# Opening stage of a graph and expert network, by chunks of tokens, with the sums' zero fill behind the edges' first loads

## The chip, the cores and the metric

One core of one Trainium2 chip. The metric is the device time of one launch in microseconds, lower is better. A core has five engines that run their own streams of instructions: TensorE (PE), VectorE (DVE), ScalarE (ACT), GpSimd (POOL) and SyncE (SP, which here only starts transfers), and 16 DMA engines that serve the queues of SP, ACT and POOL.

## The reference

Eight layers over 2500 tokens of width 256 (float32), each with a residual: graph layers and mixtures of experts by turns. Only the first one matters here:

```python
def _layernorm(x, axis=-1, eps=1e-05):
    m = jnp.mean(x, axis=axis, keepdims=True)
    v = jnp.var(x, axis=axis, keepdims=True)
    return (x - m) / jnp.sqrt(v + eps)
...
    msg = jax.nn.relu(x[src] + edge_attr @ We + be)
    agg = jax.ops.segment_sum(msg, dst, num_segments=N)
    h = (1.0 + GIN_EPS) * x + agg
...
x = x + _L0_gnn_ref(_layernorm(x, axis=-1), edge_index, edge_attr_64, L0_gnn_We, L0_gnn_be, ...)
```

There are 42500 edges; `src` and `dst` name tokens. A later expert layer has a graph of its own with 131072 edges.

## The kernel before

Tokens lie as 125 partitions by 20 tiles (`P, T = 125, 20`), 256 columns each, in `X`. The kernel is a chain of stages; at the end of each, `stage_end` makes PE, ACT, VectorE and SP wait for each other (L170 to L179). POOL is not part of that: it runs one long stream of its own through the edges stage and waits on semaphores alone.

**Opening stage** (`setup_sp`, `setup_dve`, and on ACT only `stats_act`). SP's queue loads all of x, then constants, the bias row `L0_gnn_be`, the edges' ends (`SRCI`, `DSTI`) and those of the later graph (`S2I`, `D2I`). `spread` (L183) makes two DMAs of each such transfer, of 112 and 13 partitions. Then SP writes zeros to the two tables `sums` in device memory (2500 + 128 rows of 257 floats each), into which the edges' messages are added later. VectorE waits for all loads (L357), prepares the edges' keys (L360 to L371), takes the statistics of x (`bn_stats` per tile, then small steps over 20 columns, a square root on ACT, a reciprocal; L278), makes `XN = (x - mean) * rstd` in two passes over all tiles and `x_table = XN + be` in a third (L375 to L377). SP stores `x_table` to device memory and waits for the landing (L346 to L348). VectorE meanwhile prepares the keys of the later graph (L380 to L385).

**Edges stage** (`edges_*`). The edges are taken in 340 blocks of 125, four blocks to a group, 85 groups. For each block POOL gathers the rows of `x_table` by `SRCI` (L670), eight blocks ahead; PE adds to them the product of the edge features, which SP loads a group ahead (L424), and `WE` (L503, L510); ACT takes the relu (L557); PE sums rows of equal `dst` (L488); ACT copies the sums out (L560), and POOL adds them to one of the two tables `sums`, even blocks to one and odd ones to the other, by an accumulating scatter (L682), which waits for the one two blocks before. VectorE finds which edges of a block share a `dst` (L582 to L604), and counts pairs of tokens (L461 on PE, L469 on VectorE). From group 13 on POOL also adds counts of pairs to the table `pairs1` (L642), three in four blocks. SP has the tables of pairs (25 MB each) filled with zeros between its loads of features: five DMAs of 1 MB after every second group for `pairs1`, in the first five rounds, and two per round for `pairs2` in the next 25 (L433).

What SP issues stands in one queue in the order of its code.

## Time and profile before

| | us |
|---|---|
| median of 3 runs | 6421.23 |
| lowest, highest | 6410.73, 6425.58 |
| the profiled execution, its own time | 6456.31 |
| its span (first to last instruction) | 6454.5 |
| VectorE busy in the span | 3631.2 (56%) |
| POOL busy | 3154.2 (49%) |
| PE busy | 5210.1 (81%) |
| first instruction of the edges stage on VectorE | 64.35 |

The profile is one execution, taken by the hardware profiler; times of its rows are counted from the first instruction. DVE is VectorE, SPq is SP's sequencer that issues DMAs, "L187" is line 187 of the kernel (there the helper `spread`, so that loads, stores and fills share that line and are told apart by their names). A duration of a DMA's row at SPq is that of its issue, not of its transfer.

### The profile page before, as it was taken

The page shows a single profiled execution, that of the slowest core. Times are in us where ns is not written, and L with a number is a line of the kernel's source. Part 1 is how long each engine was busy: PE and PEld are TensorE (multiplying, and loading weights), DVE is VectorE, ACT ScalarE, POOL GpSimd, SP SyncE. Part 2 cuts the span into 40 slices and gives each one's busy share as a digit, 9 for nine tenths or more (in the row PEclk, how much of TensorE's full clock was granted, in tenths as well). Part 3 has the DMA queues.
Part 4 walks back from the last instruction along what each step waited for, and adds up shares of the span by engine and source line. Part 5 has one row for each costly group of instructions (what it writes and reads, how often), then busy time and mean ns, then how long its engine had stood idle before and what let it go on. Part 6 is the DMA issues. An engine that isn't in the chain of part 4 may idle for free.

```text
span 6454.5 us, 83449 instructions
## 1 busy us (share of the span) xinstructions
PE 5210.1 (81%) x25972; PEld 3278.9 (51%) x25972; DVE 3631.2 (56%) x7555; ACT 1666.4 (26%) x2745; POOL 3154.2 (49%) x2148
## 2 busy tenths in 40 slices
PE   4777677678599998999658889776657999999889
PEld 3555555566455576557556666771113333222356
DVE  6777777687611212121224511679996998677732
ACT  1111111111222201220122221236761003555521
POOL 2577777788888877787768777002220000000000
PEclk9887887788789988999887889899997999999889
DMA  6765566644555587559798866964441001222100
GB/s 171 175 119 109 110 111 112 102 66 64 66 17 18 7 101 65 15 7 112 78 186 89 82 43 49 182 129 131 112 114 44 28 28 38 73 76 76 54 17 26
DMA packets 537607, 515.98 MB, mean 80 GB/s; under 512 B 262861, under 2 KB 494230, under 8 KB 531390
## 3 DMA queue, kind: packets, MB, share of 16 engines
q1 hardware_dynamic: 275694, 422.98, 30.3%
q0 software_dynamic: 261696, 90.13, 23.5%
q8 instruction: 133, 2.18, 0.2%
q14 instruction: 84, 0.69, 0.1%
HBM read 359.18 MB, written 153.71 MB: 79 GB/s over the span
## 4 chain that ended last, share of the span: by engine, by line
PE 47%; DVE 12%; SPq 6%; issue 5%; DMA 3%; ACT 1%; DVEq 0%; POOL 0%; ACTq 0%; POOLq 0%
SPq L187 6%; PE PS L909 6%; PE PS L881 6%; PE PS L2087 6%; PE PS L1926 5%; PE PS L1270 4%; PE PS L892 4%; DVE MXS L1967 3%; DVE WORK L1810 3%; PE PS L1565 3%; PE PS L1061 2%; PE PS L1050 2%; PE PS L245 2%; PE PS L1947 2%; PE PS L1252 1%
## 5 line engine op out<-in xcount | busy, mean ns | idle before, releaser
L642 POOL DMA_INDIRECT pairs<-PAIR_CNT,PAIR_IDX x1364 | 2154.2, 1579 | 570.4 <-issue 436.9
L469 DVE SCALAR_TENSOR_TENSOR XT<-PS,ROWS,XT 128x512 f32<-128x512 f32 (+1 forms) x1364 | 938.2, 745 | 146.1 <-PE PS L461 135.6
L999 DVE SCALAR_TENSOR_TENSOR X<-PS,G,X 125x256 f32<-125x256 f32 x440 | 192.9, 480 | 828.7 <-PE PS L909 768.2
L682 POOL DMA_INDIRECT sums<-WORK,ROWS x340 | 529.3, 1557 | 263.0 <-issue 200.6
L2156 DVE SCALAR_TENSOR_TENSOR WORK<-WORK 125x1000 f32<-125x1000 f32 x400 | 462.3, 1197 | 200.5 <-ACT WORK L2126 196.5
L1926 PE MATMUL PS<-ROWS 32*125 32x500 f32 x3200 | 454.6, 638 | 60.7 <-DVE X L2148 31.8
L1967 DVE TENSOR_REDUCE MXS<-PS 125x4 f32<-125x2000 f32 x200 | 438.8, 2236 | 41.2 <-PE PS L1947 37.2
L2126 ACT ACTIVATE WORK<-PS 125x1000 f32<-125x1000 f32 x400 | 380.0, 1002 | 287.2 <-PE PS L2075 287.2
L510 PE MATMUL PS<-WORK,IDENT 125*125 125x256 f32 x680 | 258.6, 468 | 241.5 <-DMA WORK<-x_table,WORK 241.2
L461 PEld LDWEIGHTS PS<-IDENT,ROWS 128*128 128x128 f32 (+1 forms) x2728 | 433.4, 226 | 29.4 <-issue 0.7
L1800 POOL TENSOR_TENSOR WORK<-WORK,ROWS 125x500 f32<-125x500 f32 x100 | 126.1, 1261 | 651.5 <-ACT WORK L1772 651.5
L461 PE MATMUL PS<-IDENT,ROWS 128*128 128x128 f32 (+1 forms) x2728 | 433.3, 311 | 0.0
L670 POOL DMA_INDIRECT WORK<-x_table,WORK x340 | 344.4, 1013 | 168.1 <-issue 91.1
L909 PE MATMUL PS<-WORK 128*125 128x256 f32 x1760 | 397.7, 379 | 8.9 <-ACT WORK L965 8.9
L1516 DVE CUSTOM_DVE_ANT_0 ROWS<-ROWS 125x1250 f32<-125x1250 f32 x200 | 280.9, 1458 | 219.1 <-ACT ROWS L1502 218.3
L881 PE MATMUL PS<-XT,WORK 128*128 128x500 f32 x880 | 394.4, 592 | 6.6 <-DVE X L951 4.0
L488 PE MATMUL PS<-WORK 125*125 125x257 f32 x680 | 269.0, 482 | 154.2 <-DVE WORK L583 124.3
L909 PEld LDWEIGHTS PS<-WORK 128*125 128x125 f32 x1760 | 329.4, 188 | 103.8 <-issue 59.9
L1270 PE MATMUL PS<-Y,WORK 125*125 x1600 | 357.0, 387 | 13.1 <-DMA WORK<-pairs 13.0
L1482 PE MATMUL PS<-IDENT,WORK 125*125 125x125 f32 x1920 | 254.6, 301 | 127.7 <-ACT ROWS L1502 69.7
L1270 PEld LDWEIGHTS PS<-Y,WORK 125*125 125x125 f32 x1600 | 306.5, 192 | 68.0 <-issue 20.2
L1482 PEld LDWEIGHTS PS<-IDENT,WORK 125*125 125x125 f32 x1920 | 248.5, 215 | 133.8 <-issue 70.8
(288 smaller groups left out, 7717.5 us busy)
## 6 DMA issues: line engine op xcount, KB each, us to landing
WORK<-pairs SPq DMA_DIRECT2D x400, 218.8 KB
pairs<-ROWS SPq DMA_DIRECT2D x75, 976.6 KB
WORK<-pairs SPq DMA_DIRECT2D x48, 1093.8 KB
WORK<-pairs SPq DMA_DIRECT2D x80, 546.9 KB
pairs<-PAIR_CNT,PAIR_IDX POOLq DMA_INDIRECT x1364
WORK<-pairs SPq DMA_DIRECT2D x40, 382.8 KB
XT<-pairs SPq DMA_DIRECT2D x12, 1093.8 KB
mask_t<-ROWS SPq DMA_DIRECT2D x40, 273.4 KB
```

The source lines that it names most:

```text
L187: sp.dma_start(dst[lanes], src[lanes], allow_slow_non_contiguous=True).then_inc(sem(name), 16)
L461: ins = pe.matmul(PS[0:n, bank, q * n:(q + 1) * n], cols[0:n, q:q + 1].to_broadcast([n, n]), IDENT[0:n, 0:n], start=True, stop=True)
L469: st.go(dve.scalar_tensor_tensor(KEY_JUNK[0:n, q, 0:SUPER * n], PS[0:n, bank, 0:SUPER * n], cols[0:n, q:q + 1], weights, ALU.is_equal, ALU ...
L642: pool.indirect_dma_start(table, bass.IndirectOffsetOnAxis(idx[:, n:n + 1], 0), cnt[:, n:n + 1], None, compute_op=ALU.add).then_inc(sem(do ...
L682: pool.indirect_dma_start(sums[c], bass.IndirectOffsetOnAxis(SROW[:, k % 8:k % 8 + 1], 0), SUMMED[:, k % 8, :], None, compute_op=ALU.add). ...
L881: ins = pe.matmul(PS[:, m, 0:CH], w1[:, k, m * 128:(m + 1) * 128], XT[:, k, c * CH:(c + 1) * CH], start=k == 0, stop=k == 1)
L909: ins = pe.matmul(PS[0:P, 6 + j // 2, (j % 2) * D:(j % 2 + 1) * D], h, w3[:, k, :], start=k == 0, stop=k == kk - 1)
L1270: ins = pe.matmul(sums_of(j), TABLE_IN[u][0:P, j * P:(j + 1) * P], Y256[:, ds(i * TABLES + u, 1), :], start=False, stop=False, skip_group_ ...
L1482: ins = pe.matmul(PS[0:P, 3 * b + j // 4, j % 4 * P:(j % 4 + 1) * P], bufs[m % len(bufs)][c][0:P, j, b * P:(b + 1) * P], IDENT[0:P, 0:P], ...
L1926: ins = pe.matmul(PS[0:P, banks[g], 0:CH], HT[group(g), m, t * P:(t + 1) * P], HT[group(g), m, c * CH:(c + 1) * CH], start=True, stop=last)
L1967: dve.tensor_reduce(MXS[:, at:at + G4], PS[0:P, b:b + G4, 0:CH], AX, ALU.max).then_inc(sem("l3m_read"), 1)
L2156: dve.scalar_tensor_tensor(E3[q % 8], E3[q % 8], 1.0, A3[n % 4][0:P].unsqueeze(1).to_broadcast([P, 2, CH]), ALU.min, ALU.mult).then_inc(se ...
```

## The change

The x load, the statistics, the normalised rows and the store go by five chunks of four tiles. SP issues ten DMAs for x, chunk by chunk, and then stores each chunk of the table when its sums are ready; it no longer waits for the landing. The small loads go to ACT's queue. Statistics and the small steps run over two sets of chunks, 0 to 2 and 3 to 4; the two passes that made `XN` become one ACT instruction per tile (scale and bias per partition), and VectorE keeps the third pass, by chunk. The keys' steps stand behind the last chunk. The zero fill of `sums` leaves the opening and stands in `edges_sp` behind the loads of `WE` and of group 0's features, ahead of the zero tails of the pair tables and of group 1's features; its rows are laid out ten to a transfer row. POOL waits for all five chunks of the table, not for the zeros; its first eight gathers no longer wait for PE's count, and the first scatter-add to each table waits for that table's zeros.

```diff
--- before.py
+++ after.py
@@ -323,42 +323,90 @@
         def spares_of(rows, n):
             return SPARES[0:rows].unsqueeze(1).to_broadcast([rows, n // SUPER, SUPER])
 
+
+
+        NORM_GROUPS = ((0, 3), (3, NC))
+        X_ROWS = lambda v, c: v.rearrange("(t p) d -> p t d", p=P)[:, 4 * c:4 * c + 4, :]
+        T0 = Y[:, 0:T * D].rearrange("p (t d) -> p t d", d=D)
+        SMALL_LOADS = 10
+
         def setup_sp(sp):
-            load = Loads(sp, "setup_loaded")
-            load.spread(X[:], a["x"].rearrange("(t p) d -> p t d", p=P))
+            for c in range(NC):
+                spread(sp, f"x_in{c}", X[:, 4 * c:4 * c + 4, :], X_ROWS(a["x"], c))
+            for c in range(NC):
+                sp.wait_ge(sem("t0_ready"), c + 1)
+                spread(sp, "t0_stored", X_ROWS(x_table, c), T0[:, 4 * c:4 * c + 4, :])
+            stage_end(sp)
+
+        def setup_act(act):
+            load = lambda to, what: act.dma_start(to, what, allow_slow_non_contiguous=True
+                                                  ).then_inc(sem("small_loaded"), 16)
             load(IDENT[:], a["ident"])
             load(TRI[:], a["tri"])
             load(SPARE[:], a["spare"])
             load(ROW[:, 0, :], bcast(a["L0_gnn_be"], P))
-            sp.wait_ge(sem("lanes_ready"), 1)
-            load.spread(SRCI, a["src"].rearrange("(p k) -> p k", p=P))
-            load.spread(DSTI, a["dst"].rearrange("(p k) -> p k", p=P))
+            act.wait_ge(sem("lanes_ready"), 1)
+            for to, what in ((SRCI, a["src"]), (DSTI, a["dst"])):
+                for lanes in LANES:
+                    load(to[lanes], what.rearrange("(p k) -> p k", p=P)[lanes])
             load(S2I, a["L2_ffn_edge_index"][0].rearrange("(p k) -> p k", p=P2))
             load(D2I, a["L2_ffn_edge_index"][1].rearrange("(p k) -> p k", p=P2))
-            sp.wait_ge(sem("zero_ready"), 1)
-            for c in range(2):
-                spread(sp, "zeroed", sums[c][0:N, :].rearrange("(t p) d -> p t d", p=P),
-                       ZERO[:, 0:AGG].unsqueeze(1).to_broadcast([P, T, AGG]))
-                sp.dma_start(sums[c][N:N + 128, :].rearrange("(a p) d -> p a d", p=64),
-                             ZERO[0:64, 0:2 * AGG].rearrange("p (a d) -> p a d", d=AGG)).then_inc(sem("zeroed"), 16)
-            load.wait()
-            sp.wait_ge(sem("t0_ready"), 1)
-            spread(sp, "t0_stored", x_table.rearrange("(t p) d -> p t d", p=P),
-                   Y[:, 0:T * D].rearrange("p (t d) -> p t d", d=D))
-            sp.wait_ge(sem("t0_stored"), LOADED)
-            stage_end(sp)
+            for g, (c0, c1) in enumerate(NORM_GROUPS):
+                some = slice(4 * c0, 4 * c1)
+                act.wait_ge(sem("ln0_var"), g + 1)
+                act.activation(C20[2][:, some], RSTD[:, some], ACT.Sqrt).then_inc(sem("ln0_std"), 1)
+                act.wait_ge(sem("ln0_shift"), g + 1)
+                for t in range(4 * c0, 4 * c1):
+                    act.activation(XN[:, t, :], X[:, t, :], ACT.Identity, bias=C20[1][:, t:t + 1],
+                                   scale=RSTD[:, t:t + 1]).then_inc(sem("ln0_norm"), 1)
+            stage_end(act)
 
         def setup_dve(dve):
             dve.memset(SRCI[96:128], 0).then_inc(sem("lanes_ready"), 1)
-            dve.memset(ZERO, 0.0).then_inc(sem("zero_ready"), 1)
+            dve.memset(ZERO, 0.0)
             dve.memset(ZEROS[:], 0.0)
             dve.memset(ONES[:], 1.0)
             dve.memset(CONST[:, 0:1], BIG)
-            dve.wait_ge(sem("setup_loaded"), 12 * 16)
             st = Steps(dve, "setup_steps")
-
             st.go(dve.memset(SUMMED[96:128], 0.0))
             st.go(dve.memset(PAIR1_CNT[96:128], 0.0))
+
+            def stats(g):
+                c0, c1 = NORM_GROUPS[g]
+                some = slice(4 * c0, 4 * c1)
+                for c in range(c0, c1):
+                    dve.wait_ge(sem(f"x_in{c}"), LOADED)
+                    for t in range(4 * c, 4 * c + 4):
+                        st.go(dve.bn_stats(STATS[:, t, :], X[:, t, :]))
+                st.wait()
+                me, mo, ve, vo = (STATS[:, some, c] for c in (1, 4, 2, 5))
+                c0, c1, c2, c3 = (v[:, some] for v in C20)
+                st.go(dve.tensor_tensor(c0, me, mo, ALU.add))
+                st.go(dve.tensor_tensor(c1, me, mo, ALU.subtract))
+                st.step(dve.tensor_tensor(c2, ve, vo, ALU.add))
+                st.go(dve.tensor_scalar(MEAN[:, some], c0, 0.5, None, ALU.mult))
+                st.step(dve.tensor_tensor(c3, c1, c1, ALU.mult))
+                st.go(dve.tensor_scalar(c0, c3, 0.25, EPS_LN, ALU.mult, ALU.add))
+                st.step(dve.tensor_scalar(c1, c2, 1.0 / D, None, ALU.mult))
+                dve.tensor_tensor(RSTD[:, some], c1, c0, ALU.add).then_inc(sem("ln0_var"), 1)
+                dve.wait_ge(sem("ln0_std"), g + 1)
+                st.step(dve.reciprocal(RSTD[:, some], c2))
+                dve.scalar_tensor_tensor(c1, MEAN[:, some], -1.0, RSTD[:, some], ALU.mult, ALU.mult
+                                         ).then_inc(sem("ln0_shift"), 1)
+
+            def table(c):
+                dve.wait_ge(sem("ln0_norm"), 4 * c + 4)
+                dve.tensor_tensor(T0[:, 4 * c:4 * c + 4, :], XN[:, 4 * c:4 * c + 4, :],
+                                  ROW[:, 0, :].unsqueeze(1).to_broadcast([P, 4, D]), ALU.add
+                                  ).then_inc(sem("t0_ready"), 1)
+
+            stats(0)
+            dve.wait_ge(sem("small_loaded"), SMALL_LOADS * 16)
+            table(0)
+            stats(1)
+            for c in range(1, NC):
+                table(c)
+
             st.go(dve.tensor_copy(SROW[96:128], SPARE[96:128, 0:1].to_broadcast([32, 8])))
             st.go(dve.tensor_copy(SRCF[0:P], SRCI[0:P]))
             st.step(dve.tensor_copy(DSTF[0:P], DSTI[0:P]))
@@ -370,13 +418,6 @@
             st.step(dve.tensor_tensor(by_super(KMS), by_super(KEYF[0:P]), spares_of(P, K1), ALU.subtract))
             st.go(dve.tensor_copy(by_super(PAIR1_IDX[96:128]), SPARES[96:128].unsqueeze(1)
                                   .to_broadcast([32, K1 // SUPER, SUPER])))
-            stats_dve(dve, "ln0")
-            Yv = Y[:, 0:T * D].rearrange("p (t d) -> p t d", d=D)
-            st.step(dve.tensor_tensor(Yv, X[:], over_last(MEAN[:], D), ALU.subtract))
-            st.step(dve.tensor_tensor(XN, Yv, over_last(RSTD[:], D), ALU.mult))
-            dve.tensor_tensor(Yv, XN, over_tiles(ROW[:, 0, :]), ALU.add).then_inc(sem("t0_ready"), 1)
-
-
             st.go(dve.tensor_copy(S2F, S2I))
             st.step(dve.tensor_copy(D2F, D2I))
             st.go(dve.tensor_scalar(S2F, S2F, float(N - 1), float(N), ALU.min, ALU.mult))
@@ -425,6 +466,12 @@
                              if not isinstance(g, int) else a["edge_t"][:, 0:GR * P]).then_inc(sem(f"ea_loaded{u}"), 16)
 
             group(0, 0)
+            for c in range(2):
+                spread(sp, f"zeroed_sums{c}", sums[c][0:N, :].rearrange("(q p r) d -> p q (r d)", p=P, r=10),
+                       ZERO[:, 0:10 * AGG].unsqueeze(1).to_broadcast([P, 2, 10 * AGG]))
+                sp.dma_start(sums[c][N:N + 128, :].rearrange("(a p) d -> p a d", p=64),
+                             ZERO[0:64, 0:2 * AGG].rearrange("p (a d) -> p a d", d=AGG)
+                             ).then_inc(sem(f"zeroed_sums{c}"), 16)
             for table in (pairs1, *pairs2):
                 sp.dma_start(table[PAIRS:PAIRS + 128 * SUPER, :].rearrange("(p a) o -> p (a o)", p=64),
                              ZERO[0:64, 0:2 * SUPER]).then_inc(sem("zeroed1" if table is pairs1 else "zeroed2"), 16)
@@ -661,12 +708,12 @@
 
         def edges_pool(pool):
             pool.sem_inc(sem("rows_in"), 8)
-            pool.wait_ge(sem("t0_stored"), LOADED)
-            pool.wait_ge(sem("zeroed"), 2 * (LOADED + 16))
+            pool.wait_ge(sem("t0_stored"), NC * LOADED)
 
             def gather(k):
 
-                pool.wait_ge(sem("edge_added"), k + 1)
+                if k >= 8:
+                    pool.wait_ge(sem("edge_added"), k + 1)
                 pool.indirect_dma_start(GATH[:, k % 8, :], None, x_table,
                                         bass.IndirectOffsetOnAxis(SRCI[:, k:k + 1], 0)
                                         ).then_inc(sem(f"gathered{k % 8}"), 16)
@@ -674,6 +721,8 @@
             def add(k):
                 c = k % 2
                 pool.wait_ge(sem("sum_kept"), k + 3)
+                if k < 2:
+                    pool.wait_ge(sem(f"zeroed_sums{c}"), LOADED + 16)
                 if k % GR == 0:
                     pool.wait_ge(sem("rows_coded"), k // GR + 1)
                 if k >= 2:
@@ -2248,8 +2297,7 @@
         @block.scalar
         def _(act):
             here[0] = 0
-            stats_act(act, "ln0")
-            stage_end(act)
+            setup_act(act)
             edges_act(act)
             gin_act(act)
             l0f_norm_act(act)
```

## Rows read from the trace of the kernel before

**Rows 1.** Timeline of the opening: start us, us, engine, line, operation [idle before <-releaser].

```profile
0.75 3.62 SPq L187 DMA_DIRECT2D X<-in_x  x2
...
11.16 12.24 SPq L187 DMA_DIRECT2D sums<-ROWS  x2
22.57 1.77 DVE L360 MEMSET WORK<- 32x2056 f32 x1 [15.46 <-DMA ROWS<-in_L_ffn_edge_index]
...
24.73 0.17 DVE L362 CAST ROWS<-SPARE 32x8 int32<-32x8 f32 x1
...
27.72 6.63 DVE L282 BATCH_NORM_STATS2 STATS<-X  x20
...
36.18 5.49 DVE L375 TENSOR_TENSOR Y<-X,MEAN 125x5120 f32<-125x5120 f32 x1
...
52.64 0.69 DVE L380 CAST ROWS<-ROWS 128x1024 f32<-128x1024 int32 x1
52.81 3.50 SPq L187 DMA_DIRECT2D x_table<-Y  x2
...
56.55 1.22 DVE L385 TENSOR_TENSOR ROWS<-ROWS 128x1024 f32<-128x1024 f32 x1
64.35 0.06 DVE L566 MEMSET WORK<- 125x2 f32 x1 [6.58 <-SPq L177]
```

**Rows 2.** Waits of SP's own queue, 0 to 130: us in total, times, longest.

```profile
SPq L174 <- DMA x_table<-Y: 7.7, 1, 7.7
```

**Rows 3.** Windows of 10 us: PE, PEld, DVE, ACT, POOL busy, PEclk, DMA, GB/s.

```profile
30.00:40.00 10.00, 0.00 (x0) 0.00 (x0) 9.54 (x24) 0.22 (x1) 0.00 (x0) 1.00 1.02 243
40.00:50.00 10.00, 0.00 (x0) 0.00 (x0) 9.93 (x3) 0.00 (x0) 0.00 (x0) 1.00 0.04 11
```

**Rows 4.** Windows of 25 us in the edges stage, same columns.

```profile
1310.00:1335.00 25.00, 18.40 (x102) 14.07 (x100) 22.02 (x82) 5.01 (x13) 20.46 (x15) 0.98 0.48 68
```

**Rows 5.** Timeline of the stage behind the edges: a chunk load issued by SP.

```profile
1710.04 0.84 SPq L187 DMA_DIRECT2D Y<-sums  x2
```

**Rows 6.** Transfers in 2 to 22: queue, packets, MB, share of 16 engines.

```profile
q1 hardware_dynamic: 4287, 4.83, 107.8%
```

**Rows 7.** ACT by line and shape: busy us, mean ns | idle before.

```profile
L557 ACT ACTIVATE WORK<-PS 125x256 f32<-125x256 f32 x340 | 130.9, 385 | 712.5 <-PE PS L510 622.8 <-issue 83.7 <-remote 6.0
...
L1422 ACT ACTIVATE ROWS<-PS 125x500 f32<-125x500 f32 x75 | 44.0, 587 | 77.0 <-PE PS L1414 76.7 <-issue 0.3
...
L812 ACT ACTIVATE XT<-WORK,COLS 128x500 f32<-128x500 f32 x10 | 7.1, 790 | 0.8 <-DVE COLS L747 0.8
```

**Rows 8.** Transfers in 93 to 105: q1 is SP's queue, q0 is POOL's.

```profile
q1 hardware_dynamic: 279, 2.73, 77.9%
q0 software_dynamic: 310, 0.40, 18.7%
```

**Rows 9.** Transfers in 66 to 84.

```profile
q0 software_dynamic: 384, 1.05, 19.7%
```

**Rows 10.** Timeline of the first two groups of edges.

```profile
67.89 0.76 PE L500 MATMUL PS<-IDENT,ROWS 125*125 125x125 f32 x2 [67.89 <-DMA WORK<-in_edge_t]
...
83.66 0.38 PE L500 MATMUL PS<-IDENT,ROWS 125*125 125x125 f32 x2
...
85.22 1.61 POOL L682 DMA_INDIRECT sums<-WORK,ROWS  x1 [9.92 <-DVE ROWS L591]
```

**Rows 11.** Timeline of SP's queue, 0 to 1700.

```profile
120.50 7.03 SPq L433 DMA_DIRECT2D pairs<-ROWS  x5
148.11 14.65 SPq L424 DMA_DIRECT2D WORK<-in_edge_t  x2
163.43 7.29 SPq L433 DMA_DIRECT2D pairs<-ROWS  x5
...
242.48 8.41 SPq L433 DMA_DIRECT2D pairs<-ROWS  x5
```

**Rows 12.** All of line L642: ns min/median/max, first and last start.

```profile
L642 POOL DMA_INDIRECT pairs<-PAIR_CNT,PAIR_IDX x216: 1543/1566/1804, 349.3 to 1708.0; - x108
```

## The prediction

> **What bounds the kernel now.** I read the opening as a timeline first, to see which engine works when. SP asks for x at 0.75 us, but VectorE's first real step waits 15.46 us and starts at 22.57, when the last of all the loads (the edge index) has landed; from there VectorE alone works, key steps from 24.73, statistics at 27.72, three whole passes over x of 5.49 us each from 36.18, the second list's keys from 52.64 to 57.77, while the store of the table goes out at 52.81 [rows 1]. So loads, VectorE and store follow one another. The waits of SP's own queue say what ends the stage: 7.7 us for the landing of that store, after which the edges stage begins at 64.35 [rows 1, 2]. The table by windows shows the unused cover: in 40 to 50 us VectorE is busy 9.93 of 10 us and the DMA share is 0.04, and in 30 to 40 the DMA engines are full (1.02), though by then they carry only the sums' zero fill [rows 3].
>
> The opening is 64.35 of 6454.5 us, so what matters is whether a shift of the edges' start reaches the end. The edges stage is carried by POOL in its long later part: in a window there POOL is busy 20.46 of 25 us, and what is left is 0.30 us between its 15 instructions [rows 4]; no idle time is there that could absorb an earlier start. I therefore count a shift of the first groups of edges one for one.
>
> **The change part by part.** Times are counted from the span's start; S is the start of the edges stage, 64.35 before.
>
> *Loads.* x comes in five chunks of ten DMAs on SP, the ten small loads move to ACT's queue. An issue of a chunk of this shape costs SP 0.84 us a pair (the sums' loads of a later stage) [rows 5], so five pairs are about 4.2 us against 3.62 for x now [rows 1]: hidden, as the data takes longer. ACT's ten take about what they took on SP, from the end of x's issue (4.37) to that of the fill (11.16), 6.8 us; ACT has nothing else to do before the square root. If that cover were gone, it would be late by these 6.8 at most. What the loads are worth depends on t2, the landing of chunk 2. The engines moved 4.83 MB in 20 us, 0.241 MB/us [rows 6]. If the first three chunks (1.54 MB) had them alone, t2 is 2 + 6.4 = 8.4; if the small loads (1.65 MB) take turns with them, 2 + 3.1/0.241 = 14.8; if nothing lands before the last load does now, 22.5. I take 16, the middle case and a little for the landing, because both queues are full from the start.
>
> *Statistics, rows, table.* Twenty bn_stats take 6.63 us, 0.33 each; from their end (34.35) to the first pass (36.18) the small steps, square root and reciprocal take 1.83 [rows 1]; one more small step (the shift) makes 2.0. ACT now normalises tile by tile, 125x256 with two per-partition operands, a form that the trace lacks. Nearest rows: 128x500 with both operands, SBUF to SBUF, 0.79 us, ten of them in 7.1 us, 0.71 apart; 256 against 500 columns without them, 0.385 against 0.587 [rows 7]. So 0.79 - 0.20 = 0.59 each, 0.50 apart, between 0.385 and 0.79. VectorE's add per chunk is a fifth of 5.49, 1.1 us. The chain: t2 = 16; four bn_stats 1.3 and the small steps 2.0 give 19.3; four rows on ACT 2.1 give 21.4; table 0 ends 22.5 (the small loads, 15 to 20, are there); eight bn_stats and small steps 2.65 + 2.0 end 27.1; tables 1 and 2 end 29.3, table 3 30.4; ACT's twentieth row ends 31.2, table 4 32.3. Two of three VectorE passes (11 us) thus go to ACT, beside the rest.
>
> *Key steps.* All of them now stand behind the tables: 27.72 - 24.73 = 3.0 and 57.77 - 52.64 = 5.1 [rows 1], so VectorE ends at 40.4 and S is 40.5. What is late next is the store: the whole of it took 11.3 us from its issue (52.81) to the end of SP's wait, so four fifths from 28.2 (table 1) end at 37.3. It lies under the key steps with 3 us to spare, and SP no longer waits for it. POOL does, and starts its first gathers at about 37.5, ahead of the stage, since these eight no longer wait for PE's count. S moves by **64.35 - 40.5 = 24 us** (bounds: t2 = 22.5 gives S = 47 and 17.5 us; t2 early, with the small loads at 18, gives S = 38 and 26 us).
>
> *The fill.* The sums' zeros (two tables, 5.40 MB in six DMAs) leave the opening, where they ran under VectorE's work, and go on SP's queue behind the edge weights and group 0's features, ahead of the pair tables' tails and group 1's features. While the queue is full SP is held at the issue (12.24 us for the first two now) [rows 1], so whoever stands behind waits for the data, not for SP. Beside pair fills the engines move 3.15 MB in 12 us, 0.263 MB/us (2.73, 0.40 and a little code) [rows 8]. In group 0 the engines are nearly free: eight gathers, 1.05 MB in 384 packets in 18 us [rows 9]. Three of the eight go out before the fill bites; the other five are 240 packets, and POOL's queue got 310 in 12 us beside a fill [rows 8], so they need 9 us where PE takes 19 for the group: hidden. The first scatter-add comes at 85.22, S + 20.9 [rows 10]; it and the second each wait for one table's zeros. Queued behind these waits on POOL are gathers 8 and 9, needed two groups on. The fill with the five gathers is 6.04 MB, 23 us, S + 2 to S + 25; group 1's features land at S + 26. PE begins group 1 at 83.66, S + 19.3 [rows 10]: PE stands 6.7 us. I take **6 us lost**, as POOL's first scatter-adds go on meanwhile. From below, nothing is lost if they catch up wholly; a gain is excluded, as PE's first step waits for a load that is not moved (67.89). From above: four blocks of edges beside a pair fill take 27.6 us (120.50 to 148.11), the next four without one 15.3 (to 163.43) [rows 11], a pattern that comes three more times (23 to 27 against 13 to 17): 12 us for one group. I take less than that because the scatter-adds, which suffer, hardly run in group 0.
>
> The pair fills behind it are late by as much. They are issued by 250.89 now, and POOL's first pair add is at 349.3 [rows 11, 12], some 95 us later: hidden.
>
> **The sum:** 24 - 6 = 18 us. The profiled execution took 6456.3 (span 6454.5) and would take 6438; it stands 35 us above the median of the three runs, and a difference is what I carry over: 6421.2 - 18 = **6403**.
>
> **The rivals.** *The loads land no earlier.* With t2 at 22.5 the gain is 17.5 - 6 = 11.5: 6410, inside what can't be told from no change. For it: the engines were already full in 2 to 22 us [rows 6], and every byte loaded stays. Against: x was asked for first and its bytes are 2.56 of 4.2 MB. The Trainium skill ("DMA: Bandwidth & Descriptors", "Issuing engines are not separate DMA queues") says that transfers begun by different engines run on the same 16 DMA engines and interleave, and that only issue time is saved; by that the move to ACT's queue brings nothing and may put small loads ahead of x. No run here shows ACT's queue.
>
> *One group at the fill's price.* If group 0 or 1 pays the 12 us of [rows 11] in full, 24 - 12 = 12: 6409.
>
> *Swallowed.* The early start is lost before POOL becomes the bound (its wait for the pair fills, say, or the granted clock falling earlier): 6421. Against it stand the 95 us above.
>
> *Slower.* The fill and the pair fills merge into one backlog. The pair fills go out by groups done, and the engines have little left beside them: if 5.4 MB more are not worked off between two rounds, groups 0, 1, 4 and 6, which now run without a fill, run at the price of one with it: 4 x 12.3 = 49 us against 24, so 6446. It decides from two groups on (24/12.3). For it: the new descriptors are ten rows long (10,280 bytes, against 1,028 now), and in the stretch beside a fill SP's queue had 279 packets and POOL's 310, one for one, so POOL's 125 short packets per scatter-add each stand behind a long one [rows 8]. The Trainium skill ("DMA: Bandwidth & Descriptors", "Queues, rings and completion order") says that each DMA engine goes round the queues that have work, one packet at a time; by that rule the long rows make every turn of POOL's queue dearer. The trace agrees (279 against 310). Against it: the scatter-adds begin at S + 20.9, when some 4 us of the fill are left.
>
> **How the numbers follow.** Forecast 0.62 (its own range 6392 to 6408: the fill costing 0 to 8, and some 5 us of scatter, a third of the 15 us by which the three runs spread); loads no earlier 0.13; one group 0.11; swallowed 0.07; slower 0.07. A measurement of this kernel can tell about 0.2%, 13 us, from no change. The forecast is faster by more (0.62), the next three lie within it (0.31). The range runs from 26 us of gain with nothing lost and 9 us for the runs' scatter, 6386, to just past the swallowed case, 6424.
>
> **What would show it.** Right: the edges' first VectorE step at 38 to 43 us; the store's last chunk landed before it; no VectorE wait over 5 us between tables; the first PE step of group 1 at S + 20 to S + 27 after a wait for its features; POOL's first scatter-add at S + 21. Wrong in the loads: VectorE's wait for a chunk still ending near 22. Wrong in the fill: group 1 later than S + 31, or POOL waiting over 5 us for the zeros. Wrong in the carry-over: S moved by 24 but POOL's first pair add moved by less than 10.

## The result and the profile after

The changed kernel takes 6398.34 us (median of 13 runs, 6391.53 to 6411.34), the kernel before 6421.23 (median of 13 runs on the same chip, 6393.56 to 6444.87). The ratio is 0.997, with a 95% interval of 0.9956 to 0.9984: 10 to 28 us gained, 19 in the middle, where 18 were forecast. The profiled execution of the changed kernel took 6396.15 us (span 6394.3).

The timeline of the opening and the first groups, as in [rows 1] and [rows 10] with the same columns (start us, us, engine, line, operation, [idle before <-releaser]), and at its end POOL's first pair add and last scatter-add:

```profile
9.73 2.71 DVE L380 BATCH_NORM_STATS2 STATS<-X 125x6 f32<-125x256 f32 x8
14.08 1.40 DVE L380 BATCH_NORM_STATS2 STATS<-X 125x6 f32<-125x256 f32 x4 [1.65 <-DMA X<-in_x]
...
17.39 6.00 ACT L360 ACTIVATE ROWS<-X,C,RSTD 125x256 f32<-125x256 f32 x12 [0.50 <-DVE C L394]
19.57 1.22 DVE L399 TENSOR_TENSOR Y<-ROWS,ROW 125x1024 f32<-125x1024 f32 x1 [2.22 <-ACT ROWS L360]
20.83 11.32 SPq L187 DMA_DIRECT2D x_table<-Y  x10
...
25.25 4.04 ACT L360 ACTIVATE ROWS<-X,C,RSTD 125x256 f32<-125x256 f32 x8 [0.47 <-DVE C L394]
...
29.33 1.23 DVE L399 TENSOR_TENSOR Y<-ROWS,ROW 125x1024 f32<-125x1024 f32 x1 [0.70 <-ACT ROWS L360]
...
35.93 1.29 POOL L717 DMA_INDIRECT WORK<-x_table,WORK  x1 [35.48 <-DMA x_table<-Y]
37.49 1.28 DVE L426 TENSOR_TENSOR ROWS<-ROWS 128x1024 f32<-128x1024 f32 x1
39.08 0.06 DVE L613 MEMSET WORK<- 125x2 f32 x1 [0.30 <-SPq L177]
40.33 1.06 SPq L187 DMA_DIRECT2D sums<-ROWS  x2
49.89 9.14 SPq L476 DMA_DIRECT2D pairs<-ROWS  x3
58.14 1.61 POOL L731 DMA_INDIRECT sums<-WORK,ROWS  x1 [12.08 <-DVE ROWS L638]
...
67.12 1.58 POOL L731 DMA_INDIRECT sums<-WORK,ROWS  x1 [6.07 <-DMA sums<-ROWS]
68.15 0.75 PE L547 MATMUL PS<-IDENT,ROWS 125*125 125x125 f32 x2 [11.85 <-DMA WORK<-in_edge_t]
...
327.75 1.58 POOL L689 DMA_INDIRECT pairs<-PAIR_CNT,PAIR_IDX  x1 [0.30 <-ACT WORK L607]
...
1673.79 1.54 POOL L731 DMA_INDIRECT sums<-WORK,ROWS  x1 [0.30 <-issue]
```

What was a row of steps is now a pipeline. VectorE takes statistics from 9.73 and waits 1.65 us for chunk 2 (14.08), where the wait for all loads held it until 22.57 before, ACT normalises from 17.39 beside it, and the stores go out from 20.83 while later rows are still being computed. The edges' first VectorE step stands at 39.08 against 64.35: S is 25.3 us earlier, and the idle time before it is 0.30 us. POOL's first gather was let go by the table's landing at 35.93, ahead of S. The rows at 67.12 and 68.15 show the other side: the second scatter-add waited 6.07 us for its table's zeros, and PE waited 11.85 us for group 1's features.

SP's queue by its waits, as [rows 2] (us in total, times, longest), 0 to 130:

```profile
SPq L187 <- DVE Y L399: 17.6, 4, 12.5
SPq L177 <- DVEq L174: 6.4, 1, 6.4
```

The 7.7 us for the store's landing are gone; SP now waits for VectorE's tables and at the stage's end for VectorE, which is the opening's last engine.

The windows that answer to [rows 3] (PE, PEld, DVE, ACT, POOL busy, PEclk, DMA share, GB/s):

```profile
10.00:20.00 10.00, 0.00 (x0) 0.00 (x0) 5.69 (x23) 2.82 (x7) 0.00 (x0) 1.00 0.77 218
20.00:30.00 10.00, 0.00 (x0) 0.00 (x0) 8.85 (x23) 7.64 (x16) 0.00 (x0) 1.00 0.44 124
30.00:40.00 10.00, 0.00 (x0) 0.00 (x0) 9.25 (x22) 0.00 (x0) 3.22 (x3) 1.00 0.53 159
```

ACT, which was busy 0.22 of 10 us under VectorE's passes before [rows 3], is busy 7.64 in 20 to 30, and VectorE has 8.85 and 9.25 of the 10 in 20 to 30 and 30 to 40.

What moved where: transfers in 2 to 20 (q1 is SP's queue, q10 ACT's), and in 40 to 68, the stretch of the fill (q0 is POOL's); queue, packets, MB, share of 16 engines:

```profile
q1 hardware_dynamic: 2617, 2.53, 55.1%
q10 hardware_dynamic: 1158, 1.65, 33.2%
...
q1 hardware_dynamic: 1497, 6.90, 81.5%
q0 software_dynamic: 480, 1.05, 13.2%
```

4.18 MB in 18 us are 232 GB/s, about what one queue moved before [rows 6]. In the second stretch the engines are 94.7% busy over the 28 us.

How far the shift reaches is read off POOL. In the timeline of the kernel before, its last scatter-add stands here:

```profile
1706.20 1.54 POOL L682 DMA_INDIRECT sums<-WORK,ROWS  x1 [0.31 <-issue]
```

The first pair add went from 349.3 [rows 12] to 327.75, 21.6 us, so 3.7 of the 25.3 were given back by then; the last scatter-add is 32.4 us earlier. The profiled execution of before took 35 us more than the median, but little of that lies ahead of this row: with only the fill moved (an experiment below, profiled within 2 us of its median) the row stands at 1703.95, and in two more executions of the changed kernel it stands at 1664.02 and 1668.69. The shift isn't used up within the edges stage.

### The profile page after: what moved, and what is told of

Same layout as the page of the kernel before. It is cut to its first block, busy times and chain, and to the rows that moved or that the text cites. A ratio compares the mean times of both kernels' runs of the same rounds, so it can differ in the third digit from the quotient of the medians.

```text
span 6394.3 us, 83450 instructions
## 1 busy us (share of the span) xinstructions
PE 5210.4 (81%) x25972; PEld 3280.1 (51%) x25972; DVE 3619.7 (57%) x7568; ACT 1676.7 (26%) x2766; POOL 3159.6 (49%) x2148
## 3 DMA queue, kind: packets, MB, share of 16 engines
q10 hardware_dynamic: 1158, 1.65, 0.1%
## 4 chain that ended last, share of the span: by engine, by line
PE 49%; DVE 12%; SPq 6%; issue 3%; DMA 3%; ACT 1%; DVEq 0%; POOL 0%; ACTq 0%; POOLq 0%
PE PS L958 6%; PE PS L930 6%; PE PS L2136 6%; SPq L187 6%; PE PS L1319 6%; PE PS L1975 5%; DVE MXS L2016 4%; DVE WORK L1859 4%; PE PS L941 4%; PE PS L1614 3%; PE PS L1110 2%; PE PS L1099 2%; PE PS L245 2%; PE PS L1996 1%; PE PS L1301 1%
## 5 line engine op out<-in xcount | busy, mean ns | idle before, releaser
L2016 DVE TENSOR_REDUCE MXS<-PS 125x4 f32<-125x2000 f32 x200 | 438.8, 2235 | 41.3 <-PE PS L1996 37.3
```

What stands on the lines that cost most here:

```text
L2016: dve.tensor_reduce(MXS[:, at:at + G4], PS[0:P, b:b + G4, 0:CH], AX, ALU.max).then_inc(sem("l3m_read"), 1)
```

## The experiments

Three marks are read in each trace: S, the edges' first VectorE step; the second scatter-add and PE's first step of group 1, counted from S; and POOL's first pair add, the first place at which the start of the edges and the fill have both been paid for. Where executions of one kernel can be set side by side they lie up to 4 us apart in this last mark and up to 4.5 us in its distance from S, so smaller differences mean nothing by themselves.

| kernel | S | group 1 on PE | second scatter-add | first pair add | its distance from S | time, us |
|---|---|---|---|---|---|---|
| before | 64.35 | S+19.3 | S+24.1 | 349.3 | 285.0 | 6421.23 |
| changed | 39.08 | S+29.1 | S+28.0 | 327.75 | 288.7 | 6398.34, ratio 0.997 |
| changed, again | 39.31 | S+26.8 | S+26.3 | 323.98 | 284.7 | 6399.66, ratio 0.997 |
| changed, a third time | 38.44 | S+29.1 | S+28.7 | 327.63 | 289.2 | 6393.91, ratio 0.997 |
| fill alone moved | 63.97 | S+29.7 | S+29.2 | 352.37 | 288.4 | 6425.91, ratio 1.0013 |
| fill in the opening | 42.83 | S+18.9 | S+23.7 | 321.65 | 278.8 | 6396.95, ratio 0.9972 |
| fill in the opening, again | 42.25 | S+19.3 | S+24.1 | 325.60 | 283.3 | 6393.39, ratio 0.9968 |
| fill twice | 38.06 | S+52.5 | S+30.6 | 341.07 | 303.0 | 6421.53, one run |
| group 1's features first | 39.95 | S+17.3 | S+29.4 | 327.54 | 287.6 | 6397.51, one run |
| short rows | 38.17 | S+31.3 | S+30.4 | 323.58 | 285.4 | 6387.08, one run |
| one queue | 39.78 | S+26.6 | S+26.0 | 323.28 | 283.5 | 6378.8, one run |
| rows on VectorE | 49.81 | S+32.5 | S+31.9 | 342.75 | 292.9 | 6406.46, one run |
| half the fill in each place | 38.91 | S+19.1 | S+23.9 | 318.44 | 279.5 | 6395.24, ratio 0.9958 |

Of the kernels with one run, "fill twice" ran beside 25 runs of before with a median of 6416.91, the other four beside one run of before, 6408.01. Runs of the changed kernel on one chip differ by up to 34 us (6383.26 to 6417.31), so the time of a single run decides nothing; these five are read by their marks.

### The same kernel again

Edit: none.

> The changed kernel itself once more, to see how far its own trace scatters from execution to execution. S is the start of the edges stage (VectorE's first step there; 64.35 us before, 39.08 after), P52 is POOL's first pair add (349.3 before, 327.8 after). Both theories: S within 0.5 us of 39.1; P52 within some 3 us of 327.8.

> The changed kernel a third time, beside the two others on one chip. S 38 to 40, P52 at S + 284 to S + 289; time 0.3% below before.

Measured: 6399.66 us (8 runs; ratio 0.997, 0.9958 to 0.9981) and 6393.91 us (12 runs; 0.997, 0.9956 to 0.9983), on two chips. The gain repeats; the mean of the first pair add over the three executions is 326.5, 22.8 us ahead of before. Group 1 and the second scatter-add wait each time, but not equally long: PE 11.85, 7.18 and 9.35 us, the second scatter-add 6.07, 2.38 and 4.58 us. The first pair add of the second execution (323.98) lies a little outside the 3 us that I expected.

### The fill alone moved

In the kernel before, the fill goes from the opening to its new place; the opening stays as it was.

```diff
-            sp.wait_ge(sem("zero_ready"), 1)
-            for c in range(2):
-                spread(sp, "zeroed", sums[c][0:N, :].rearrange("(t p) d -> p t d", p=P),
-                       ZERO[:, 0:AGG].unsqueeze(1).to_broadcast([P, T, AGG]))
...
             group(0, 0)
+            for c in range(2):
+                spread(sp, f"zeroed_sums{c}", sums[c][0:N, :].rearrange("(q p r) d -> p q (r d)", p=P, r=10),
+                       ZERO[:, 0:10 * AGG].unsqueeze(1).to_broadcast([P, 2, 10 * AGG]))
...
-            pool.wait_ge(sem("zeroed"), 2 * (LOADED + 16))
...
+                if k < 2:
+                    pool.wait_ge(sem(f"zeroed_sums{c}"), LOADED + 16)
```

> The opening as before; only the sums' zero fill is moved behind group 0's loads. Theory A (the fill was under VectorE's work in the opening, the gain is the chunks'; behind group 0 the fill costs 4 to 6 us through group 1's features): S within 1 us of 64.35, group 1's first PE step waits 9 to 12 us, P52 353 to 356, time 4 us above before, so not to be told from it. Rival B (the fill held the opening up, and its move is the gain): S falls by 10 us or more, P52 below 340.

Measured: 6425.91 us (10 runs) against 6416.91 (25 runs) beside it, ratio 1.0013 (1.0 to 1.0026). Its timeline at S, at group 1 and at the first pair add:

```profile
63.97 0.06 DVE L566 MEMSET WORK<- 125x2 f32 x1 [6.71 <-SPq L177]
...
93.63 0.75 PE L500 MATMUL PS<-IDENT,ROWS 125*125 125x125 f32 x2 [5.23 <-DMA WORK<-in_edge_t]
...
352.37 1.58 POOL L642 DMA_INDIRECT pairs<-PAIR_CNT,PAIR_IDX  x1 [0.30 <-issue]
```

S stays where it was: in the old opening the fill lay wholly under the wait for loads and VectorE's work. The first pair add is 3.0 us later than before. So moving the fill earns nothing of its own; the time says it costs 0 to 17 us. PE waited 5.23 us for group 1's features and not the 9 to 12 that I expected, because group 0 itself ended only at 88.4 (S+24.4). Here its gathers start at 64.89, behind S and beside the fill, while in the changed kernel they start at 35.93, ahead of S; so this run doesn't price the fill as it stands in the changed kernel.

### The fill in the new opening

```diff
             for c in range(NC):
                 spread(sp, f"x_in{c}", X[:, 4 * c:4 * c + 4, :], X_ROWS(a["x"], c))
+            sp.wait_ge(sem("zero_ready"), 1)
+            for c in range(2):
+                spread(sp, f"zeroed_sums{c}", sums[c][0:N, :].rearrange("(q p r) d -> p q (r d)", p=P, r=10),
+                       ZERO[:, 0:10 * AGG].unsqueeze(1).to_broadcast([P, 2, 10 * AGG]))
...
             group(0, 0)
-            for c in range(2):
-                spread(sp, f"zeroed_sums{c}", sums[c][0:N, :].rearrange("(q p r) d -> p q (r d)", p=P, r=10),
-                       ZERO[:, 0:10 * AGG].unsqueeze(1).to_broadcast([P, 2, 10 * AGG]))
```

> Chunks as in the changed kernel, but the fill stays in the opening, on SP's queue behind x's loads and ahead of the table's stores. Theory A (the fill has no place in the short opening: loads, 5.4 MB and stores are then one row of transfers): the stores land at 47 to 52 us, SP is held at their issue, S 44 to 50, P52 335 to 340; half or more of the gain is lost. Rival B (chunking alone brings it, the fill is hidden in either place): S 39 to 40, P52 324 to 328, as group 1's features are then not late.

> The kernel with chunks and the whole fill in the opening once more, on the same chip as the half fill, to see whether its S + 278.8 holds. Theory A (no fill behind S): S 42 to 44, P52 at S + 278 to S + 284. Rival (S + 278.8 was scatter): P52 at S + 285 or later.

Measured: 6396.95 us (10 runs; ratio 0.9972, 0.996 to 0.9985) and 6393.39 us (12 runs; 0.9968, 0.9958 to 0.9979), beside 6399.66 and 6393.91 for the changed kernel on the same chips. The timeline:

```profile
8.24 4.35 SPq L187 DMA_DIRECT2D sums<-ROWS  x2
14.34 1.41 DVE L387 BATCH_NORM_STATS2 STATS<-X 125x6 f32<-125x256 f32 x4 [1.90 <-DMA X<-in_x]
...
21.08 21.18 SPq L187 DMA_DIRECT2D x_table<-Y  x10
42.83 0.06 DVE L614 MEMSET WORK<- 125x2 f32 x1 [3.86 <-SPq L177]
45.25 1.15 POOL L718 DMA_INDIRECT WORK<-x_table,WORK  x1 [44.79 <-DMA x_table<-Y]
...
66.57 1.58 POOL L732 DMA_INDIRECT sums<-WORK,ROWS  x1 [0.30 <-issue]
...
321.65 1.58 POOL L690 DMA_INDIRECT pairs<-PAIR_CNT,PAIR_IDX  x1 [0.30 <-ACT WORK L608]
```

and its windows, in the columns from above:

```profile
10.00:20.00 10.00, 0.00 (x0) 0.00 (x0) 5.43 (x23) 2.57 (x6) 0.00 (x0) 1.00 1.07 329
20.00:30.00 10.00, 0.00 (x0) 0.00 (x0) 8.85 (x23) 7.90 (x17) 0.00 (x0) 1.00 1.02 370
```

My first expectation was wrong: I had put S at 44 to 50 and the first pair add at 335 to 340. x's chunk 2 came at 14.34 (14.12 the second time), within the 13.05 to 14.96 of the six executions that have the changed kernel's opening as it is (its own three, fill twice, group 1 first, short rows); the fill used engines that were free. What it did cost is the store behind it: its ten issues stretch over 21.18 us, 1.5 of them in waits for VectorE's tables (11.32 us with 5.1 of such waits in the changed kernel), VectorE waited 3.86 us for SP at S, and the table's landing let POOL's first gather go at 45.25 instead of 35.93. That is 3.7 us of S. In return the second scatter-add waits for nothing (0.30 us before it) and the first pair add is as early as in the changed kernel or earlier. The chunked opening with the fill inside makes the whole gain; the two places for the fill can't be told apart by time. Gathers that start ahead of S aren't needed for it either, as here they start at S+2.4.

### The fill twice

A second fill of the same size, into tables that nothing reads, stands behind the first.

```diff
+        unused = [dram(f"unused{c}", [N + 128, AGG]) for c in range(2)]
...
+            for c in range(2):
+                spread(sp, f"zeroed_unused", unused[c][0:N, :].rearrange("(q p r) d -> p q (r d)", p=P, r=10),
+                       ZERO[:, 0:10 * AGG].unsqueeze(1).to_broadcast([P, 2, 10 * AGG]))
```

> The changed kernel with a second fill of the same size, of two tables that nothing uses, right behind the first. It prices the fill behind group 0. Theory A (the first fill is mostly under group 0, so what lies beyond shows in full): group 1 waits for its features some 19 to 21 us longer than the 11.85 us of the changed kernel, P52 342 to 350. Rival C (the fill is absorbed by slack in the first 52 blocks, whatever its size): P52 below 335. Rival D (it starves POOL's queue for long behind it): P52 above 358.

Measured: 6421.53 us (one run). PE's group 1 and the first pair add:

```profile
90.56 0.75 PE L555 MATMUL PS<-IDENT,ROWS 125*125 125x125 f32 x2 [32.85 <-DMA WORK<-in_edge_t]
...
341.07 1.58 POOL L697 DMA_INDIRECT pairs<-PAIR_CNT,PAIR_IDX  x1 [0.30 <-issue]
```

PE's wait grew by 21 us (32.85 against 11.85), the first pair add came 13 to 17 us later than in the three executions of the changed kernel. The expected 342 to 350 was just missed. Bytes behind S cost, but by this run alone one can't say through whom: this fill delays PE and scatter-adds alike.

### Group 1's features ahead of the fill

```diff
             group(0, 0)
+            group(1, 1)
             for c in range(2):
...
-                group(i * 2 + 1, 1)
                 group(i * 2 + 2, 0)
+                group(i * 2 + 3, 1)
```

> The changed kernel, but group 1's features go out ahead of the fill (later loads and fills keep their order). So far POOL's first pair add comes at S + 288.7 and S + 284.7 in two executions of the changed kernel, S + 288.4 with the old opening and the moved fill, S + 285.0 before and S + 278.8 with the fill in the opening: the moved fill costs some 5 us behind S. Theory A (that price is PE's wait for group 1's features): no such wait, PE begins group 1 at S + 17 to S + 20, pair adds from S + 279 to S + 284. Rival C (the price is the backlog on the DMA engines and the second scatter-add's wait for its zeros, whoever waits first): the wait goes, yet pair adds still begin at S + 285 to S + 289.

Measured: 6397.51 us (one run). PE's first step of group 1, and POOL's first two scatter-adds and first pair add:

```profile
57.29 0.38 PE L550 MATMUL PS<-IDENT,ROWS 125*125 125x125 f32 x2
...
59.29 1.61 POOL L734 DMA_INDIRECT sums<-WORK,ROWS  x1 [12.37 <-DVE ROWS L641]
...
69.33 1.57 POOL L734 DMA_INDIRECT sums<-WORK,ROWS  x1 [7.13 <-ACT WORK L610]
...
327.54 1.58 POOL L692 DMA_INDIRECT pairs<-PAIR_CNT,PAIR_IDX  x1 [0.30 <-issue]
```

This run tells against the prediction's own account. PE began group 1 without a wait, 10.9 us sooner than in the changed kernel (57.29 against 68.15), and POOL's first pair add didn't move: 327.54 against 327.75, or S+287.6 against S+284.7 to S+289.2. The second scatter-add still came at S+29.4, after a wait of 7.13 us. (The row names an ACT copy, which is a later block's. That the zeros ended this wait is inferred from the changed kernel, whose row names them at the same place.)

### Short rows

```diff
-                spread(sp, f"zeroed_sums{c}", sums[c][0:N, :].rearrange("(q p r) d -> p q (r d)", p=P, r=10),
-                       ZERO[:, 0:10 * AGG].unsqueeze(1).to_broadcast([P, 2, 10 * AGG]))
+                spread(sp, f"zeroed_sums{c}", sums[c][0:N, :].rearrange("(t p) d -> p t d", p=P),
+                       ZERO[:, 0:AGG].unsqueeze(1).to_broadcast([P, T, AGG]))
```

> The changed kernel, but the fill in rows of 1,028 bytes as before, in its new place. The rule that each DMA engine goes round the queues packet by packet: POOL's queue gets more turns, its gathers land sooner, the fill itself ends later. Theory A (no scatter-add runs in group 0, gathers are eight ahead, so turns for POOL's queue are worth nothing there): group 1's wait for its features 12 to 16 us instead of 11.85, pair adds from S + 285 to S + 291. Rival D (the long rows starve POOL, and that is the fill's price): pair adds from S + 279 to S + 283.

Measured: 6387.08 us (one run). The second scatter-add and the first pair add:

```profile
68.57 1.58 POOL L731 DMA_INDIRECT sums<-WORK,ROWS  x1 [6.65 <-DMA sums<-ROWS]
...
323.58 1.58 POOL L689 DMA_INDIRECT pairs<-PAIR_CNT,PAIR_IDX  x1 [0.30 <-issue]
```

With descriptors of 1,028 bytes in place of 10,280 the second scatter-add waits 6.65 us in place of 6.07, and the distance from S to the first pair add, 285.4, lies among the changed kernel's 284.7 to 289.2. That the long rows hold up POOL doesn't show here. The Trainium skill ("DMA: Bandwidth & Descriptors", "Queues, rings and completion order") says that each DMA engine goes round the queues that have work, one packet at a time. If so, long packets would make a short one's turn dearer; in this run nothing of that kind shows, but the changed kernel has only two scatter-adds between 40 and 68 us, so there was little to hold up.

### One queue

The ten small loads stand on SP behind x and ahead of the stores.

```diff
-            load = lambda to, what: act.dma_start(to, what, allow_slow_non_contiguous=True
-                                                  ).then_inc(sem("small_loaded"), 16)
+            load = lambda to, what: sp.dma_start(to, what, allow_slow_non_contiguous=True).then_inc(sem("small_loaded"), 16)
...
-            act.wait_ge(sem("lanes_ready"), 1)
+            sp.wait_ge(sem("lanes_ready"), 1)
```

> The changed kernel, but the ten small loads stand on SP's queue behind x's chunks. Theory A (both queues share the DMA engines, so it only changes who lands first: chunk 2 at 9 to 11 instead of 14.1, the small loads at 19 to 22 instead of some 16; VectorE waits for the small loads ahead of the first table): S 39 to 42.5. Rival E (a queue of its own brings bytes faster in sum): all loads land 3 us or more later, S above 43. Rival F (x's chunks were what S hung on): S 36 to 38.

Measured: 6378.8 us (one run). VectorE's statistics and its first table, in its timeline:

```profile
9.73 4.02 DVE L379 BATCH_NORM_STATS2 STATS<-X 125x6 f32<-125x256 f32 x12
...
20.27 1.22 DVE L398 TENSOR_TENSOR Y<-ROWS,ROW 125x1024 f32<-125x1024 f32 x1 [4.65 <-DMA ROWS<-in_L_ffn_edge_index]
```

Chunk 2 was there in time: twelve statistics run through from 9.73 to 13.75. But the small loads came behind x, and the first table waited 4.65 us for the last of them, so it began at 20.27 instead of 19.57. S is 39.78, within the 38.06 to 39.95 of the six executions that have the changed kernel's opening. The move to ACT's queue thus brings nothing that shows. The Trainium skill ("DMA: Bandwidth & Descriptors", "Issuing engines are not separate DMA queues") says that transfers begun by different engines share the same 16 engines and that only issue time is saved; the run agrees, as the order of arrival changed and the end hardly did. (The time of this single run lies below every run of the changed kernel, 6383.26 being its lowest of 33; with an opening no faster and a first pair add of 323.28, no mark of the opening explains it, and it wasn't repeated.)

### The rows on VectorE

```diff
-                for t in range(4 * c0, 4 * c1):
-                    act.activation(XN[:, t, :], X[:, t, :], ACT.Identity, bias=C20[1][:, t:t + 1],
-                                   scale=RSTD[:, t:t + 1]).then_inc(sem("ln0_norm"), 1)
...
+                st.step(dve.tensor_tensor(t0, X[:, 4 * c:4 * c + 4, :], wide(MEAN), ALU.subtract))
+                st.step(dve.tensor_tensor(xn, t0, wide(RSTD), ALU.mult))
```

> The changed kernel, but the normalised rows are made by VectorE again, two passes per chunk, and ACT only takes the square root. Theory A (VectorE is the chain of the opening, so both passes lie on it, less its 3 us of waits for ACT): S 46 to 49, pair adds from 331 to 338. Rival (the store or the loads bind, and VectorE has room): S below 43.

Measured: 6406.46 us (one run), and S:

```profile
49.81 0.06 DVE L610 MEMSET WORK<- 125x2 f32 x1 [0.30 <-SPq L177]
```

S is 10.7 us later than in the changed kernel, a little past the 46 to 49 that I expected; two passes of 5.49 us [rows 1] are 11.0. The first pair add, 342.75, also lies past the 331 to 338 expected; it is S+292.9. The table's store had landed at 44.8, ahead of S, so it didn't bind. VectorE is the opening's chain, and of the 25 us about 10.7 are ACT's, which leaves 14.6 for the earlier start of the statistics and the hidden store together; these two weren't taken apart.

### Half the fill in each place

Table 0's fill goes into the opening, table 1's behind group 1's features, and four key steps go from the end of the opening into VectorE's wait for the first normalised rows.

```diff
+            sp.wait_ge(sem("zero_ready"), 1)
+            fill(sp, 0)
...
             group(0, 0)
-            for c in range(2):
-                spread(sp, f"zeroed_sums{c}", sums[c][0:N, :].rearrange("(q p r) d -> p q (r d)", p=P, r=10),
-                       ZERO[:, 0:10 * AGG].unsqueeze(1).to_broadcast([P, 2, 10 * AGG]))
+            group(1, 1)
+            fill(sp, 1)
...
+            st.go(dve.tensor_copy(S2F, S2I))
+            st.step(dve.tensor_copy(D2F, D2I))
+            st.go(dve.tensor_scalar(S2F, S2F, float(N - 1), float(N), ALU.min, ALU.mult))
+            st.step(dve.tensor_scalar(K2F, D2F, float(N), NO_KEY, ALU.is_ge, ALU.mult))
             table(0)
```

> The changed kernel with one table's fill in the opening (behind x's loads) and the other's behind group 0 and group 1's features, and with four of the later graph's key steps (2.6 us) put into VectorE's wait for the small loads and ACT's first rows. The moved fill so far costs S to P52 some 5 us (285 to 289 against 279 to 285), group 1's wait was not its reason, and the whole fill in the opening costs S 3.7 us. Theory A (the fill is paid by its bytes behind S, and one table fits under the opening): S 36.5 to 38.5, no wait of PE for group 1, P52 at S + 281 to S + 285, so 318 to 323; time 2 to 8 us below the changed kernel, hardly to be told from it. Rival (half a fill costs as much as a whole one, since the second scatter-add waits all the same): P52 at S + 286 or later, 323 to 327.

Measured: 6395.24 us (12 runs; ratio 0.9958, 0.9943 to 0.9973), beside 6393.91 for the changed kernel on the same chip. The key steps, S, the second scatter-add and the first pair add:

```profile
19.45 0.69 DVE L414 CAST ROWS<-ROWS 128x1024 f32<-128x1024 int32 x1 [3.19 <-DMA ROWS<-in_L_ffn_edge_index]
...
38.91 0.06 DVE L620 MEMSET WORK<- 125x2 f32 x1 [0.30 <-DVE ROWS L435]
...
62.83 1.58 POOL L738 DMA_INDIRECT sums<-WORK,ROWS  x1 [0.30 <-issue]
...
318.44 1.58 POOL L696 DMA_INDIRECT pairs<-PAIR_CNT,PAIR_IDX  x1 [0.30 <-issue]
```

Neither PE nor the second scatter-add waits, and the first pair add is the earliest of all, 8 us ahead of the changed kernel's mean (326.5). S didn't come below 38.9, as the key steps that were to fill VectorE's wait had to wait 3.19 us themselves for the edge index. In time the version can't be told from the changed kernel: the intervals overlap (0.9943 to 0.9973, and 0.9956 to 0.9983 for the changed kernel), and 8 us are below what these runs resolve.

## Why the prediction was right, and where it was not

**The opening: right, by its own chain.** Chunk 2 ended VectorE's wait at 14.08, where I had taken 16. From there the links are as worked out, each 1.4 to 1.9 us early: ACT's first row at 17.39 (19.3), the first table from 19.57 (21.4), ACT's second batch at 25.25 (27.1), the tables' end at 30.56 (32.3), the key steps' end at 38.77 (40.4), S at 39.08 (40.5). ACT's rows came 0.50 us apart (12 in 6.00), as estimated from the nearest forms [rows 7]; the table's add took 1.22 us instead of 1.10. The store landed at 35.9 (37.3) under the key steps, and POOL's gathers began at 35.93 (37.5). The landing of chunk 2 was the mis-sized term, by 1.9 us of 16; the added table time took back a little of it. (The early bound of S, given as 38, comes out as 37.1 by the same links, with a first table from 18 to 19.1 in place of 22.5; nothing hangs on it.)

**The failed step: "The fill ... PE stands 6.7 us. I take 6 us lost, as POOL's first scatter-adds go on meanwhile."** PE stood 11.85 us in the first profiled execution, 7.18 and 9.35 in the two further ones. The features let it go at S+29.1, S+26.8 and S+29.1 rather than S+26, although the engines moved more than the 0.263 MB/us that I had put in (301 GB/s in 40 to 60 us); and in the first execution group 0 also ended sooner than I had it, at S+17.2 (S+19.6 and S+19.8 in the others; I had S+19.3). What fails is that this wait is the price: the one run without it has the first pair add where it was (327.54 against 327.75). The scatter-adds, which I let go on meanwhile, were held: the second came at S+28.0 instead of S+24.1, after 6.07 us of waiting for its zeros (2.38 and 4.58 in the others). I had that wait in the text and put it at nothing, with gathers 8 and 9 queued behind it. The list of signs named it ("POOL waiting over 5 us for the zeros"); that sign was met in the first execution only. A first step of group 1 beyond the S+27 that I had called right came in two of the three.

**The size of the loss: near the 6 us; its path: open.** In the changed kernel's first profile it is 3.7 us (288.7 against 285.0). By the table, the distance from S to the first pair add is 283.5 to 289.2 in the seven executions that have the whole fill behind S (without the doubled fill and the slower opening; mean 286.8), and 278.8 to 285.0 in the three that have it in the opening (mean 282.4): 4.4 us (5.2 with the slower opening's 292.9), with single executions that overlap. With one half in each place it is 279.5. The versions whose second scatter-add is late are those with the longer distance, whether PE waits or not. But the lateness isn't handed on as it is: POOL's third to fifth scatter-adds in the changed kernel read

```profile
70.29 1.59 POOL L731 DMA_INDIRECT sums<-WORK,ROWS  x1 [0.30 <-issue]
...
84.88 1.57 POOL L731 DMA_INDIRECT sums<-WORK,ROWS  x1 [11.70 <-issue]
...
90.76 1.58 POOL L731 DMA_INDIRECT sums<-WORK,ROWS  x1 [3.02 <-DMA sums<-WORK,ROWS]
```

and in the kernel before

```profile
101.00 1.59 POOL L682 DMA_INDIRECT sums<-WORK,ROWS  x1 [9.70 <-issue]
...
109.62 1.57 POOL L682 DMA_INDIRECT sums<-WORK,ROWS  x1 [5.73 <-issue]
...
113.44 1.58 POOL L682 DMA_INDIRECT sums<-WORK,ROWS  x1 [0.96 <-issue]
```

The third comes at S+31.2, 5.5 us ahead of before (S+36.7), and by the fifth the changed kernel is behind, S+51.7 against S+49.1. The other traces agree: in the six executions with x in chunks, rows on ACT and one whole fill behind S (the three of the changed kernel, group 1 first, short rows, one queue) the third stands at S+29.1 to S+33.6 and the fifth at S+51.0 to S+53.5; in the four with at least half the fill ahead of S (before, the fill in the opening twice, the half fill) the third stands at S+36.0 to S+37.4 and the fifth at S+47.5 to S+49.4. So the loss, about 3.6 us, is there by the fifth scatter-add without any overlap, with group 1 first (S+53.5, no wait of PE) as well; it opens between the third and the fifth, while the first pair fill runs. That fill is issued at S+23.6 in the changed kernel and at S+20.4 before. Whether its move in the queue is the cause no run tests.

**The carry-over: right at the marks that I named, in part by luck.** Of 25.3 us, 21.6 were left at the first pair add (22.8 by the mean of three executions), and 19 (10 to 28) in the time. I had argued from [rows 4] that a shift of S counts for one in POOL's stage; the rows show more than that. At POOL's last scatter-add the three executions are 32, 42 and 38 us ahead of before, and 30, 40 and 35 ahead of the kernel with the fill alone moved. The executions scatter by 10 us there, and before has one only, so how much of this growth is real stays open. That 18 and 19 agree so closely is luck to that extent.

**The rivals.** Loads that land no earlier: no, 14.08 against 22.57. One group at the fill's price of 12 us: no, the loss is 4 or so. Swallowed: no. Slower by a merged backlog: no; there is no trace of four groups at 12 us each, and even the doubled fill lost 13 to 17 us, not 49. Nor did the granted clock fall further: its mean over the span is 0.889 against 0.890. What the change itself sets out to do in its second half, putting the fill behind the edges' first loads, is neutral at best: alone it made the kernel no faster (1.0013), and with it back in the opening the gain is the same (0.9972, 0.9968).

## What to carry to other kernels

An opening in which loads, arithmetic and store follow one another is worth cutting into chunks even where it is 1% of the span: read its timeline for the engine that works alone, and split the work so that another engine takes part of it (here ACT, 10.7 of 25 us). A bulk fill went beside the loads or behind the next stage's first loads at about the same price here. And the longest wait in a profile need not be the price: taking PE's 12 us away left POOL, the engine that later sets the pace, where it was, and the lateness of POOL's own second scatter-add was made up by the third. So take a wait away by itself, and follow the engine that sets the pace past the first late step, before building on it.

## What the runs showed of the hardware

With the fill beside the loads and stores of the opening, the engines moved 329 GB/s in 10 to 20 us and 370 in 20 to 30, against 218 and 124 in the changed kernel (busy 0.77 and 0.44) and 241 in 2 to 22 before [rows 6]. I had taken some 0.24 to 0.26 MB/us as what full engines give; that is no ceiling here. The fill's long rows aren't shown to be the reason: in 40 to 60 us, with the fill behind S, rows of 10,280 bytes and what ran beside them moved 301 GB/s, rows of 1,028 bytes 287.

Behind a fill in the same queue, issuing itself took long. Three small tails of the pair tables, 2 KB each, kept SP at the issue for 9.14 us behind the sums' zeros, against 2.04 us in the kernel before. Where the table's ten stores stood behind the fill in the opening, the longest single issue took 8.15 us, against 1.03 in the changed kernel.
